# Matmuls of a constant tile in TensorE's idle stretches of an attention and expert layer

## What was changed

A tile `idle_bf` (128 x 512, bf16) is set to 0.5 by VectorE as its first instruction. `keep_clock(count, bank)` issues `count` matmuls of it, each 128 x 128 times 128 x 512, to a PSUM bank whose next use starts over. TensorE gets 8 of them at the start, 1, 2 and 2 between the parts of the prologue, 5 and 3 in step 0, 5, 3 and 4 in step 1, and 8 ahead of the last transposes.

```diff
+        idle_bf = sb("idle_bf", [128, BANK], BF16)
...
+            def keep_clock(count, bank):
+
+                for _ in range(count):
+                    nc.tensor.matmul(ps[:, bank, :], idle_bf[:, 0:128], idle_bf[:], start=True, stop=True)
+
             def step(i, pre, tail, ffn):
                 scores(i, 0)
                 if i == 0:
                     pe.wait_ge(mod_loaded, 16)
                     modulation((GA, SB, CB, GB), W2)
+                    keep_clock(5, W1)
                 if tail:
                     transpose_o(i - 1)
                 if i > 0:
                     project_v(i)
                 if ffn:
                     up(i - 2, 0)
+                if i == 1:
+                    pe.wait_ge(gate_row_ready, 2)
+                    keep_clock(5, W1)
                 if tail:
                     transpose_on(i - 1)
                 subtract_max(i, 0, 0)
                 subtract_max(i, 0, 1)
+                if i < 2:
+                    keep_clock(3, W1)
                 if tail:
                     output_projection(i - 1)
                 if ffn:
                     up(i - 2, 1)
                 scores(i, 1)
+                if i == 1:
+                    keep_clock(4, W1)
                 weigh_values(i, 0, 0)
...
+            pe.wait_ge(idle_made, 1)
+            keep_clock(8, 0)
             pe.wait_ge(silu_step, 2)
             pe.wait_ge(mod1_loaded, 16)
             modulation((SA, CA), W1)
+            keep_clock(1, 0)
             pe.wait_ge(consts_loaded, 16)
             transpose_x(0)
+            keep_clock(2, 0)
             pe.wait_ge(qkv_loaded, 16)
             project_qk(0)
             project_v(0)
+            keep_clock(2, 0)
             pe.wait_ge(consts_made, 4)
             pe.wait_ge(dens_made, 1)
             steps(step)
...
             down(B - 2, 1)
+            keep_clock(8, W0)
             for t in range(NT):
                 transpose_act(B - 1, t)
...
+            dve.memset(idle_bf[:], 0.5).then_inc(idle_made, 1)
             dve.memset(blkmax[:], -3e38).then_inc(consts_made, 1)
```

More of the change, by code:

```diff
@@ L198, in program @@
         dens_made, pads_made, earlier_beats = sem("dens_made"), sem("pads_made"), sem("earlier_beats")
+        idle_made = sem("idle_made")
         tanh_c_ready, mod_ps, gate_ps, gate_row_ready = (
```

## The computation

```python
mod = (_silu(L0_c) @ L0_wmod).reshape(8, 6, 1, -1)     # sa, ca, ga, sb, cb, gb
h = _layernorm(x) * (1 + ca) + sa
q, k, v = heads(h @ W_qkv.T)                           # 16 heads of 8
attn = softmax(where(abs(i - j) <= 32, q @ k.T / sqrt(8), -inf))
x = x + ga * ((attn @ v) @ W_o.T)
h = _layernorm(x) * (1 + cb) + sb
w = top-2 weights of sigmoid(h @ gate_weight.T)        # 2 of 8 experts, 2 of 4 groups
x = x + gb * sum_e w[e] * ((silu(h @ gate_proj[e].T) * (h @ up_proj[e].T)) @ down_proj[e].T)
```

## Baseline

| | |
|---|---|
| time, median of 2 | 194.08 us |
| profiled execution, its own time | 194.04 us |
| its span | 192.2 us |
| TensorE busy | 156.3 us (81%) |
| VectorE busy | 139.4 us (73%) |
| ScalarE busy | 100.5 us (52%) |
| mean granted clock | 0.964 |

### Its profile

How to read it: one execution, slowest core, us unless ns; L and a number is a source line. 1 busy time by engine, 2 the same in 40 slices (tenths; PEclk the granted TensorE clock), 3 DMA queues, 4 the chain that set the end, 5 groups by cost and what they waited for, 6 DMA issues and landing times.

```text
span 192.2 us, 5025 instructions
## 1 busy us (share of the span) xinstructions
PE 156.3 (81%) x1948; PEld 130.5 (68%) x1948; DVE 139.4 (73%) x382; ACT 100.5 (52%) x263; POOL 46.3 (24%) x77
## 2 busy tenths in 40 slices
PE   1696996899986999699868987799779986975944
PEld 1585985699765877488557866596658765954733
DVE  2444546556869797879969796979697959856762
ACT  3172182936495628563767357654945494543420
POOL 5010000301053024222323214320530143224130
PEclk9999999559999999999999999999999999999996
DMA  5910000000000020001000010000000000000001
GB/s 134 284 46 3 0 0 5 27 3 2 3 0 3 0 56 2 0 5 51 7 3 3 25 33 0 2 3 27 3 0 3 27 5 0 5 27 0 0 0 55
DMA packets 5831, 4.12 MB, mean 21 GB/s; under 512 B 816, under 2 KB 5424, under 8 KB 5808
## 3 DMA queue, kind: packets, MB, share of 16 engines
q1 hardware_dynamic: 5664, 3.80, 7.0%
q10 hardware_dynamic: 144, 0.00, 0.0%
HBM read 2.76 MB, written 1.05 MB: 20 GB/s over the span
## 4 chain that ended last, share of the span: by engine, by line
PE 54%; DVE 20%; issue 16%; ACT 4%; POOL 4%; DMA 1%; DVEq 0%; POOLq 0%; ACTq 0%
PE ps L553 11%; PE ps L584 8%; PE ps L644 7%; DVE blkmax L813 7%; PE ps L568 4%; DVE gate_a L905 3%; POOL act_w L325 3%; PE ps L622 3%; DVE act L909 3%; PE ps L637 3%; PE ps L692 2%; PE ps L532 2%; PE ps L624 2%; PE ps L623 2%; PE ps L533 2%
## 5 line engine op out<-in xcount | busy, mean ns | idle before, releaser
L813 DVE TRANSPOSE_TENSOR_REDUCE blkmax<-ps 128x44 f32<-128x1408 f32 x16 | 26.4, 1650 | 17.2 <-PE ps L560 17.2
L325 POOL TENSOR_TENSOR act_w<-act,cw 128x512 f32<-128x512 f32 x15 | 15.7, 1043 | 67.9 <-issue 48.7
L584 PE MATMUL ps<-probs,v_bd 128*36 128x64 f32 (+2 forms) x640 | 25.4, 239 | 6.9 <-ACT v_bd L399 6.9
L584 PEld LDWEIGHTS ps<-probs,v_bd 128*36 128x36 f32 x640 | 23.4, 122 | 11.2 <-issue 11.0
L399 ACT ACTIVATE v_bd<-ps 32x64 f32<-32x64 f32 x128 | 27.4, 214 | 1.8 <-PE ps L540 0.4
L437 ACT ACTIVATE probs<-ps 128x704 f32<-128x704 f32 x32 | 23.0, 756 | 6.6 <-PE ps L568 6.3
L553 PEld LDWEIGHTS ps<-q_sb,k_bd 32*128 32x128 f32 x640 | 22.4, 212 | 4.7 <-issue 2.4
L553 PE MATMUL ps<-q_sb,k_bd 32*128 32x96 f32 (+2 forms) x640 | 24.5, 301 | 0.9 <-ACT probs L437 0.9
L637 PE MATMUL ps<-con,act_w 128*128 128x128 f32 x64 | 10.3, 284 | 11.4 <-POOL act_w L325 5.7
L450 ACT ACTIVATE tanh_g<-ps 128x512 f32<-128x512 f32 x16 | 9.6, 597 | 17.6 <-PE ps L624 16.6
L568 PE MATMUL ps<-shift,quad_ones 128*128 128x384 f32 x64 | 16.4, 381 | 1.7 <-DVE shift L831 0.7
(11 more groups left out here) (96 smaller groups left out, 272.5 us busy)
## 6 DMA issues: line engine op xcount, KB each, us to landing
x_sb<-x SPq DMA_DIRECT2D x8, 128.0 KB, 3.4
out<-out_sb SPq DMA_DIRECT2D x7, 128.0 KB, 1.9
wgu_sb<-w_gu SPq DMA_DIRECT2D x1, 512.0 KB, 4.1
wm_sb<-wmod SPq DMA_DIRECT2D x1, 256.0 KB, 4.2
wd_sb<-w_down SPq DMA_DIRECT2D x1, 256.0 KB, 5.6
con<-consts SPq DMA_DIRECT2D x1, 244.0 KB, 3.9
wqkv_sb<-wqkv SPq DMA_DIRECT2D x1, 192.0 KB, 3.9
wm_sb<-wmod SPq DMA_DIRECT2D x1, 128.0 KB, 2.5
```

Of the source, the lines that this page charges most:

```text
L325: nc.gpsimd.tensor_tensor(act_w[:, t, :].rearrange("p (e i) -> p e i", e=E), act[:, t, :].rearrange("p (e i) -> p e i", e=E), view(cw[:, t ...
L584: last = nc.tensor.matmul(ps[p0:p0 + VW, OB, c0 + lo * KB:c0 + (hi + 1) * KB], v_bd[:, kb, hg, :], view(probs[:, t, hg, at:at + 1], [[-(QB ...
L813: nc.vector.tensor_reduce(blkmax[:, t, :, live(t):live(t) + LIVE], view(ps[:, 0, live(t) * KB:live(t) * KB + 1], [[BANK, NHG], [KB, LIVE], ...
```

## Expected

TensorE was taken to hold most of the chain of waits (54% of the span), partly at 1.2 GHz. Gains of 4.3 (prologue and step 0), 2.0 (step 1) and 1.1 us (tail) sum to 7.4: 186.7 us, range 183.8 to 190.4.

## Timing with the edit

The edit saved 3.9% of the run time.

| | before | with the change |
|---|---|---|
| time, median (lowest to highest) | 194.49 us (193.99 to 196.02, 10 runs) | 188.83 us (185.88 to 190.02, 11 runs) |
| ratio to before, 95% interval | | 0.961 (0.956 to 0.967) |
| span of the profiled execution | 192.2 us | 188.1 us |
| its mean granted clock | 0.964 | 0.973 |

What follows compares the result with a forecast made beforehand.

Steps and rivals of the forecast that it cites:

- TensorE ran at the lower level early on: Start to about 24 us: TensorE at 1.2 GHz, although the page's clock row shows 9 there.
- Prologue and step 0: Prologue and step 0: 4.3 us gained on the chain, after about 1 us taken back by fillers.
- The two score blocks and the value block: Prologue and step 0: blocks at the higher clock gain 1.07 + 1.07 + 1.15 = 3.3 us.
- The cost of added matmuls on the path: Prologue and step 0: fillers that lie on the path take about 1 us back.
- The gain of the smaller groups: Prologue and step 0: projections, row-maximum matmuls, transposes and gates give perhaps 2 us more.
- Step 1: Step 1: scores gain nothing; value block, transposes and gates after it give 1.15 + 0.9 = 2.0 us.
- The tail: Tail: sixteen down matmuls go from 3.20 to 2.1 us, saving 1.1; eight fillers, 1.9 us, fit the 2.35 gap.
- The strongest way to the other side: Start, steps 0 and 1: first fillers don't raise the clock and push the chain back; 197 us, no separate chance given.
- the end of the sum: Whole kernel: gains in prologue and step 0, step 1 and tail sum to 7.4 us, giving 186.7 us.
- the three places: Prologue and step 0 (4.3 us), step 1 (2.0 us) and the tail (1.1 us), summed to 7.4 us.

Runs made afterwards that it cites:

- the first eight alone: Whole change cut to the eight added matmuls ahead of the prologue, against the kernel before: 194.63 us, ratio 0.994 (0.990 to 0.999).
- the 187.76 us execution: Traced execution of the unedited whole change, run again beside the kernel with more added matmuls in steps 2 to 7: 187.76 us, span 186.0 us.
- 190.02 us execution: Profiled execution of the whole change, the longest of its runs: 190.02 us, span 188.1 us against 192.2 before.
- the first measurement: Whole change against the kernel before: median 188.83 us against 194.49, ratio 0.961 (0.956 to 0.967).
- the second: Whole change run again without edit, against the kernel before: 187.75 us (185.92 to 189.14, 6 runs) against 194.76, ratio 0.962.

## Looking back

### Why the prediction was right in its direction and low by two microseconds

The main cause of the gain is TensorE's clock in the prologue and steps 0 and 1: the added matmuls of 512 columns lift it from 1.2 to 2.4 GHz and hold it. In the last matmuls it is up as well, but what the added ones do for it there is shown only in part. The forty score matmuls of step 0's second half went from 2.41 to 1.34 us and the values from 2.59 to 1.44, and with the same 41 matmuls cut to 8 columns each the kernel took 1.001 times the time of before (0.996 to 1.007) against 0.961 (0.956 to 0.967) with 512; by the medians of all executions it is 1.003 against 0.971. The Trainium skill, "TensorE: Matmul & The Clock Gate", section "What's actually happening", puts it as "the default state is throttled, and activity releases the throttle". The traces agree in that, with these numbers.

The prediction was 186.7 us, 183.8 to 190.4; the time was 188.83. Point by point:

- That TensorE ran at the lower level early on, though the granted clock in the profile showed full speed there, was right: it was read from the lengths of equal blocks, and they nearly halved. The end was nearer 23 than 24 us: eight gate matmuls that began at 23.20 us took 1.06 us, where eight took 1.86 at the lower level.
- Prologue and step 0 were put at 4.3 us; two traces show 4.82 and 4.49 at the start of step 1. The two score blocks and the value block gave 3.26 of the forecast 3.3. Two terms were mis-sized. The cost of added matmuls on the path was put at 1 us, and no trace shows one: the chain of waits lists two of them, with 0.43 us, but the scores behind them start 0.25 us after VectorE has finished the block-diagonal k (`k_bd`) that they read (9.06 and 9.31 us), just as they do with the first eight alone (8.91 and 9.16 us). The gain of the smaller groups was put at 2 us, and 1.56 and 1.23 are left for it.
- Step 1 was put at 2.0 us with nothing for its scores, since the values wait for ScalarE's copies of v at either clock. It gave 2.05, and 2.08 with the matmuls of step 1 and the tail alone.
- The tail was put at 1.1 us; the sixteen down matmuls went from 3.20 to 2.01 us, and the eight added ones took 1.89 us where a gap of 2.35 had been. That the eight are the reason is not settled: with the added matmuls of the prologue and step 0 alone, and with the first eight alone, the sixteen took 2.01 us without them, as the clock had fallen at about 176 us and was up again. Where it had not fallen there, the sixteen took 3.20 and 3.55 us without wide matmuls ahead of them (before, and with 8 columns) and 2.01 us with them (in the 187.76 us execution).
- The strongest way to the other side, that the first matmuls would not raise the clock, did not come: the first score block took 1.32 us, not 2.36. But the worry behind it was sound. With the first eight alone the clock was lost at 12 us and the time was 0.994 of before.
- The step that failed is the end of the sum: it took all that follows step 1, but for the last matmuls, to run as in the trace of before. In most executions it does not. The clock falls in steps 2 to 7 or in the tail; one such fall, in step 5, made steps 2 to 7 1.5 us longer in a 187.76 us execution. In a 190.02 us execution it fell in step 2, in step 7 and in the tail and gave back 4.0 us: 8.1 saved (4.82 + 2.05 + 1.2), 4.1 left in the span. The kernel before spreads too, from 193.26 to 196.46 us at mean clocks of 0.93 to 0.965, so its one trace did not stand for all of its executions either; the slower ones were not traced.

So the saving at the three places is about 8 us where 7.4 were forecast, and it is whole only in the executions whose mean granted clock was 1.00: three of 18 of the change (twelve with a recorded clock in the first measurement, six in the second), at 185.88 to 185.95 us. The rest lay between 187.7 and 190.0. That the median still came within about 2 us of the forecast owes something to the two misses having opposite signs.

What sets whether the clock falls is open. In steps 2 to 7 it fell five times in four traces: three times in the two traces of the change, once with the added matmuls of the prologue and step 0 alone, and once with those of step 1 and the tail alone. Each time it fell at the row-maximum matmuls of a step's second half, behind the sparsest stretch of the step (gaps of 1.0, 0.9 and 0.5 us), and where the whole fall lies in steps 2 to 7 it cost 1.5 to 1.6 us. But equal gaps in the 19 other such steps of these traces passed, and filling the first of them in steps 2 to 7 left four of six executions at clocks of 0.97 to 0.98. The page of the Trainium skill named above says in the same section that the number of slow matmuls of one kernel at its start varies from run to run with the phase of the chip's watch on activity. The spread of one kernel's clocks from 0.97 to 1.00 would agree; no run here moved the phase by itself.

### What to carry to other kernels

Compare the lengths of equal blocks of matmuls early and late in a trace before trusting a clock column: where they differ by nearly two, TensorE's clock is worth as much as its instructions, and wide matmuls of a constant tile in waits that exist anyway can buy it, here at no cost on the path that a trace shows. One group at the start was not enough here: the first eight alone kept 1.5 of 4.8 us, and the later groups, each just short of its wait, gave the rest; which of them are needed was not tried. Then read the mean clock of many executions, since a part of the saving can be lost later, in stretches that the change does not touch.

### What the runs showed of the hardware that was not expected

- The granted clock reads 1.00 from the start until the first recorded fall, though matmuls ran at half speed: in the trace of before it is 1.00 from 8 to 20 us, where score blocks took 2.36 and 2.41 us. That trace holds no record of the clock before 23.1 us, where the rise is the first, and the profile's row shows a stretch without a record as 1.00. The Trainium skill, "TensorE: Matmul & The Clock Gate", section "Seeing it yourself", warns that such events can't be fully trusted; here the recorded falls agree with the lengths of blocks, and it is the missing start that misleads.
- TensorE that always has an instruction at work need not be at 2.4 GHz: before the change it was busy without a gap from 7.3 us to 14.5 us, and the last of that stretch, eight modulation matmuls, took 1.88 us against 1.06 after the change; the row-maximum matmuls at 15.2 us still took 1.65 us against 0.95 at 24.0 us. With the 8-column matmuls nearly the same work got there near 12 us, and lost it again.
- The clock fell without any long idle gap: in step 5 of the 187.76 us execution the longest in the 8 us before was 0.99 us, with TensorE busy 1.01, 1.09 and 1.54 us of the three stretches of 2 us ahead of the fall.
